# Whole first weights in order of need, key sums of the last two query groups on TensorE, and a shorter last statistic chain in an attention and feed-forward layer

## The chip, the cores and the metric

The kernel runs on the 8 NeuronCores of one Trainium2 chip, each with its own sequence of 2048 tokens and the same weights. The metric is the device time in microseconds (us) of the slowest core. The time of the kernel before is 3394.6 us, the median of 3 runs (3258.51 to 3514.51 us).

## The reference

One transformer layer with layer norms behind the sums, per core on x of 2048 tokens by 2048 channels, 16 heads of 128 and a hidden width of 5632:

```
q, k, v = proj(wq), proj(wk), proj(wv)         # x @ w.T, split into 16 heads
q, k = apply_rope(q, k, sin, cos)              # the first half of each head
att = softmax(q k^T / sqrt(128))
x = layernorm(x + (att v) @ wo.T)
gate = silu(qlinear(x, wq_gate, s_gate))       # qlinear: (w - 128) * scale
up = qlinear(x, wq_up, s_up)
x = layernorm(x + qlinear(gate * up, wq_down, s_down))
```

## The kernel before

The program is written by hand with one instruction stream per engine and semaphores between them; the order in the source is the order on the engine. Matmuls are 128x128 weights against 512 columns, in bfloat16, into eight PSUM banks of 512 columns each. Loads that convert float32 or int32 to bfloat16 are issued by GpSimd (POOL), all others by SyncE (SP); each is one DMA on its queue.

**The prologue** (L552 to L573 on TensorE) computes K, V and Q of head 0 and K of head 1. The transposed x comes in 16 loads of 512 KB (bfloat16, `xt_ld`), each with two blocks of 128 channels for half of the tokens (`hf`, 8 pairs `pr` each). The four weights `W[0]` to `W[3]` come in eight loads of half the columns (`first_w_load`, L476 to L485): four first halves, four x loads, four second halves, twelve x loads. A semaphore `wp_ld` for each set of halves lets TensorE go on when all four have landed. For each pair, TensorE then makes 16 matmuls: four weights, two blocks, two column sets of 512. So a token half takes 128 matmuls and all eight banks.

**Attention** is a loop of 512 slots `s` on every engine: `m = s // 8` is the group of 512 queries (64 groups, 4 per head), `k = s % 8` a block of 256 keys. In a slot TensorE makes two score matmuls of the next slot (L601), some matmuls of the projections of the next head (jobs, L582, `filled(s)` says how many are done before slot `s`), and two value matmuls (L630). ScalarE makes the exponentials (L732). VectorE adds the exponentials of a group into `ACC` (L861, L865) and at the end into `ACCB` (L870); TensorE multiplies that with ones (`key_sums`, L609, half a group later). From there the sums go: ScalarE copies a row (L745), SP transposes it by a DMA (L332), VectorE takes the reciprocal (L840), SP stores it (L336), SP loads it back to all partitions (L343), and VectorE scales the group's output (`y_scale`, L852). Groups 60 and 61 are scaled right into the operand of the next stage; 62 and 63 are stored (L366) and read later.

**The output projection** (L654) takes 16 token tiles `tt` of 64 matmuls, into banks 0 to 3 and 4 to 7 in turn. For each, VectorE adds x (L899, semaphore `dve_ra`), makes statistics and the negative mean over deviation, and ScalarE normalises twice (L780, L781). Tile 2 waits on TensorE for `dve_ra` of tile 0. On VectorE the scaling of groups 60 to 63 stands ahead of tile 0. ScalarE's tile 0 waits until groups 62 and 63 are stored.

**The feed-forward part** follows (L676, L682 for gate and up, L689 for down). At its end, each of the last eight token tiles goes through `evict` (L949), `add_stats` (L956, L959) and `aggregate` (L963) on VectorE, a square root on ScalarE (L802), `scale_of` (L989, L991) on VectorE and the normalisation on ScalarE (L797). `scale_of` of a tile stands behind `evict` of the next one.

## Time and profile before

| what | value |
|---|---|
| median of the runs | 3394.6 us (3258.51 to 3514.51) |
| profiled execution | 3236.97 us |
| span of its slowest core (core 4) | 3235.4 us |
| spans of all cores | 3225.5 to 3235.4 us |
| TensorE busy | 3165.0 us (98%), 14474 matmul records |
| VectorE, ScalarE, GpSimd busy | 1350.1, 866.8, 196.1 us |
| chain that ended last | TensorE 96%, DMA 3%, issue 1% |

The span runs from the first to the last instruction of a core; the execution's own time lies 1.6 us above the longest span. The rows further down are of core 4, the slowest core of this execution. The page's first slice of 81 us has TensorE busy for 5 tenths; all later slices are at 9 tenths.

### The profile page before, as it was taken

The page shows a single profiled execution, that of the slowest core. Times are in us where ns is not written, and L with a number is a line of the kernel's source. Part 1 is how long each engine was busy: PE and PEld are TensorE (multiplying, and loading weights), DVE is VectorE, ACT ScalarE, POOL GpSimd, SP SyncE. Part 2 cuts the span into 40 slices and gives each one's busy share as a digit, 9 for nine tenths or more (in the row PEclk, how much of TensorE's full clock was granted, in tenths as well). Part 3 has the DMA queues.
Part 4 walks back from the last instruction along what each step waited for, and adds up shares of the span by engine and source line. Part 5 has one row for each costly group of instructions (what it writes and reads, how often), then busy time and mean ns, then how long its engine had stood idle before and what let it go on. Part 6 is the DMA issues. An engine that isn't in the chain of part 4 may idle for free.

```text
span 3235.4 us, 40632 instructions; the slowest of 8 cores (3225.5 to 3235.4 us)
## 1 busy us (share of the span) xinstructions
PE 3165.0 (98%) x14474; PEld 1434.5 (44%) x14656; DVE 1350.1 (42%) x1871; ACT 866.8 (27%) x986; POOL 196.1 (6%) x352
## 2 busy tenths in 40 slices
PE   5999999999999989999999999999999999999998
PEld 2444444444444434444444444444444444444443
DVE  1777777777777763331111111233322211111333
ACT  0566666666666643320000000000010000000002
POOL 1000000000000000000110100000000001100000
PEclk9999999999999999999999999999999999999999
DMA  9444444433333469884444645677467656533555
GB/s 145 64 68 65 59 60 58 60 53 53 55 54 50 69 142 244 238 197 79 78 78 73 101 74 94 122 156 155 95 125 152 143 92 104 91 66 62 101 108 159
DMA packets 189060, 327.02 MB, mean 101 GB/s; under 512 B 97472, under 2 KB 113344, under 8 KB 182592
## 3 DMA queue, kind: packets, MB, share of 16 engines
q0 software_dynamic: 50112, 180.38, 35.0%
q1 hardware_dynamic: 138608, 143.51, 19.1%
q8 instruction: 122, 2.00, 0.3%
q14 instruction: 74, 0.61, 0.1%
q10 hardware_dynamic: 144, 0.52, 0.1%
HBM read 433.40 MB, written 54.39 MB: 151 GB/s over the span
## 4 chain that ended last, share of the span: by engine, by line
PE 96%; DMA 3%; issue 1%; ACT 0%; DVE 0%; POOL 0%; SPq 0%; ACTq 0%; DVEq 0%; POOLq 0%
PE PS L682 19%; PE PS L676 19%; PE PS L689 19%; PE PS L582 18%; PE PS L630 7%; PE PS L601 7%; PE PS L654 6%; PE PS L567 1%; DMA AB<-xT_c 1%; DMA AB<-AB 1%; PE PS L609 0%; ACT AB L732 0%; DMA rl_sp<-AB 0%; DMA AB<-rl_sp 0%; POOL AB L478 0%
## 5 line engine op out<-in xcount | busy, mean ns | idle before, releaser
L582 PE MATMUL PS<-AB 128*128 128x512 bf16 x2753 | 682.3, 379 | 3.7 <-ACT AB L724 0.4
L732 ACT ACTIVATE AB<-PS 128x1024 bf16<-128x1024 f32 x512 | 523.6, 1023 | 401.7 <-PE PS L601 377.2
L676 PE MATMUL PS<-AB 128*128 128x512 bf16 x2816 | 622.1, 379 | 0.0
L682 PE MATMUL PS<-AB 128*128 128x512 bf16 x2816 | 622.1, 379 | 0.0
L689 PE MATMUL PS<-AB 128*128 128x512 bf16 x2758 | 604.7, 379 | 3.1
L865 DVE TENSOR_TENSOR AB<-AB 128x1024 f32<-128x1024 f32 x384 | 468.7, 1221 | 163.8 <-ACT AB L732 158.0
L921 DVE SCALAR_TENSOR_TENSOR AB<-PS,AB 128x1024 bf16<-128x1024 f32 x88 | 113.0, 1284 | 953.0 <-PE PS L682 953.0
L789 ACT ACTIVATE AB<-PS,AB 128x1024 f32<-128x1024 f32 x88 | 98.0, 1113 | 1390.0 <-PE PS L676 1390.0
L582 PEld LDWEIGHTS PS<-AB 128*128 128x128 bf16 x2816 | 275.6, 98 | 333.2 <-issue 1.4
L682 PEld LDWEIGHTS PS<-AB 128*128 128x128 bf16 x2816 | 275.8, 98 | 332.0
L689 PEld LDWEIGHTS PS<-AB 128*128 128x128 bf16 x2816 | 275.5, 98 | 332.2
L676 PEld LDWEIGHTS PS<-AB 128*128 128x128 bf16 x2816 | 275.3, 98 | 332.5
L630 PE MATMUL PS<-AB 128*128 128x512 bf16 x1012 | 302.4, 379 | 8.1 <-ACT AB L732 3.9
L601 PE MATMUL PS<-AB 128*128 128x512 bf16 x1001 | 299.9, 379 | 1.1
L654 PE MATMUL PS<-AB 128*128 128x512 bf16 x1003 | 223.0, 382 | 7.0 <-DVE AB L899 5.9
L654 PEld LDWEIGHTS PS<-AB 128*128 128x128 bf16 x1024 | 100.7, 98 | 129.0 <-issue 10.2
L630 PEld LDWEIGHTS PS<-AB 128*128 128x128 bf16 x1024 | 99.2, 98 | 131.7 <-issue 15.5
L601 PEld LDWEIGHTS PS<-AB 128*128 128x128 bf16 x1024 | 100.2, 98 | 121.2 <-issue 0.6
L891 DVE TENSOR_SCALAR AB<-AB 128x2048 bf16<-128x2048 bf16 x88 | 58.6, 691 | 187.1 <-DMA AB<-wd_c 187.1
L509 POOL DMA_DIRECT2D AB<-wg_c x88 | 46.5, 529 | 1373.1 <-PE PS L682 1165.2
L949 DVE TENSOR_TENSOR AB<-PS,AB 128x512 f32<-128x512 f32 x64 | 44.3, 692 | 189.2 <-PE PS L689 189.2
L762 ACT CAST AB<-PS 128x512 bf16<-128x512 f32 x176 | 102.7, 583 | 3.4 <-PE PS L582 3.0
(60 smaller groups left out, 1155.6 us busy)
## 6 DMA issues: line engine op xcount, KB each, us to landing
AB<-wg_c POOLq DMA_DIRECT2D x88, 512.0 KB, 7.3
AB<-wu_c POOLq DMA_DIRECT2D x88, 512.0 KB, 9.6
AB<-wd_c POOLq DMA_DIRECT2D x88, 512.0 KB, 6.9
AB<-rl_sp SPq DMA_DIRECT2D x64, 256.0 KB, 5.9
AB<-x SPq DMA_DIRECT2D x16, 1024.0 KB, 7.0
x1f<-AB SPq DMA_DIRECT2D x16, 1024.0 KB, 9.8
AB<-x1f SPq DMA_DIRECT2D x64, 256.0 KB, 9.4
AB<-xT_c POOLq DMA_DIRECT2D x16, 512.0 KB, 50.9
```

Source lines behind the costliest of these rows:

```text
L582: mm = t.matmul(bank(6 + n % 2)[:, 0:512], W[wi % NW][:, di * 128:(di + 1) * 128], x_block(di, c), start=(di == 0), stop=(di == NDI - 1))
L601: mm = t.matmul(bank(2 * (u % 2) + kk)[:, 0:512], KT[h % 2][:, (2 * k + kk) * 128:(2 * k + kk + 1) * 128], QT[h % 2][:, (m % 4) * 512:(m % ...
L630: mm = t.matmul(bank(4 + m % 2)[:, 0:512], V[h % 2][:, (2 * k + kk) * 128:(2 * k + kk + 1) * 128], P[s % NP][:, kk * 512:(kk + 1) * 512], ...
L654: mm = t.matmul(bank((tt % 2) * 4 + c)[:, 0:512], YTB[cq % 2][:, y * 512 + (tt % 4) * 128:y * 512 + (tt % 4 + 1) * 128], WO[y][:, c * 512: ...
L676: mm = t.matmul(bank(par * 4 + c)[:, 0:512], GW[i % 3][:, di * 128:(di + 1) * 128], X1T_V[:, 4 * c:4 * c + 4, di], start=(di == 0), stop=( ...
L682: mm = t.matmul(bank(par * 4 + 2 + c)[:, 0:512], UW[i % 3][:, di * 128:(di + 1) * 128], X1T_V[:, 4 * c:4 * c + 4, di], start=(di == 0), st ...
L689: return t.matmul(bank(tt)[:, 0:512], HT[:, h2 * 1024 + tt * 128:h2 * 1024 + (tt + 1) * 128], WD[wd_buf(gi)][:, (h2 % 4) * 512:(h2 % 4 + 1 ...
L732: sc.activation(P[u % NP], bank(2 * (u % 2), 2)[:, 0:1024], AF.Exp, bias=-C_SHIFT, scale=ASCL).then_inc(act_exp, 1)
L762: sc.copy(dst, bank(6 + n % 2)[:, 0:512]).then_inc(act_job, 1)
L789: sc.activation(GS[i % 2], bank((i % 2) * 4, 2)[:, 0:1024], AF.Silu, bias=0.0, scale=SGC[:, ht:ht + 1]).then_inc(act_sil, 1)
L865: v.tensor_tensor(ACC[m % 2], ACC[m % 2], P[s % NP], AL.add).then_inc(dve_acc, 1)
L921: v.scalar_tensor_tensor(HT[:, ht * 1024:(ht + 1) * 1024], bank((i % 2) * 4 + 2, 2)[:, 0:1024], SUC[:, ht:ht + 1], GS[i % 2], AL.mult, AL. ...
```

## The change

There are four edits.

1. The four first weights are loaded whole, each with the semaphore `w_ld` of its buffer, and placed between the x loads: K and V, two x, Q, two x, K of head 1, then the rest of x. The list `PROLOGUE` sets TensorE's order: K and V with pairs 0 and 1, Q with both, K, V and Q with pairs 2 and 3, K of head 1 with pairs 0 to 3, then as before.
2. `filled(s)` is zero up to slot 3, so that the first three slots hold no projection matmuls; they are spread over the next 477 slots.
3. For groups 62 and 63 (`SUM_PE = 62`) VectorE adds nothing. TensorE multiplies the exponentials themselves with ones, two matmuls in each of the 16 last slots, into banks 6 and 7 (`l_bank`). `key_sums` of these two groups is gone. `y_scale` of 62 and 63 stands behind tile 0 and tile 1 of the output projection, and their stores stand on SP behind those tiles' transposes.
4. `scale_of` of a tile stands right behind its `aggregate`.

```
+    PROLOGUE = ([(0, (0, 1), 0), (0, (0, 1), 1), (0, (2,), 0), (0, (2,), 1), (0, (0, 1, 2), 2), (0, (0, 1, 2), 3)]
+                + [(0, (3,), pr) for pr in range(4)] + [(0, (0, 1, 2, 3), pr) for pr in range(4, 8)]
+                + [(1, (0, 1, 2, 3), pr) for pr in range(8)])
...
     def filled(s):
         if s <= 480:
-            return s * (16 * NJ - 40) // 480
+            return max(0, s - 3) * (16 * NJ - 40) // 477
...
+    def l_bank(m):
+        return bank((6 if m >= SUM_PE else 4) + m % 2)
...
-            for m in (62, 63):
-                s_.wait_ge(dve_y, m + 1)
-                s_.dma_start(out=y_sp[m // 4][:, (m % 4) * 512:(m % 4 + 1) * 512],
-                             in_=YST[m % 3]).then_inc(y_st[m % 3], 16)
...
                 if tt >= 9:
                     x1t_store(tt - 1)
+                if tt < 2:
+                    m = NM - 2 + tt
+                    s_.wait_ge(dve_y, m + 1)
+                    s_.dma_start(out=y_sp[m // 4][:, (m % 4) * 512:(m % 4 + 1) * 512],
+                                 in_=YST[m % 3]).then_inc(y_st[m % 3], 16)
...
             for i in range(NDI):
-                if i in (0, 4):
-                    for n in range(4):
-                        first_w_load(n, *W_PIECES[i // 4])
+                for wi in {0: (0, 1), 2: (2,), 4: (3,)}.get(i, ()):
+                    w_load(wi)
                 g.dma_start(out=XT[:, i * 2048:(i + 1) * 2048], in_=xT_h[i]).then_inc(xt_ld[i], 16)
...
+            for hf, which, pr in PROLOGUE:
+                t.wait_ge(xt_ld[8 * hf + pr], 16)
+                for n in which:
+                    if hf == 0 and pr == 0:
+                        t.wait_ge(w_ld[n], 16)
...
-                if k == 4 and m >= 1:
+                if k == 4 and 1 <= m <= SUM_PE:
                     key_sums(m - 1)
                 t.wait_ge(act_exp, s + 1)
+                if m >= SUM_PE:
+                    if k == 0:
+                        t.wait_ge(act_job, NJ - 1 + m - SUM_PE)
+                    for kk in range(2):
+                        mm = t.matmul(l_bank(m)[:, 0:512], ONB, P[s % NP][:, kk * 512:(kk + 1) * 512],
+                                      start=(k == 0 and kk == 0), stop=(k == 7 and kk == 1))
+                    if k == 7:
+                        mm.then_inc(pe_l, 1)
...
-                    if tt == 0 and y == 10:
-                        key_sums(NM - 1)
...
-                if tt == 0:
-                    for i in range(3):
-                        sc.wait_ge(y_st[i], y_stored(NM - 1, i))
...
-                    if k == 1:
+                    if m >= SUM_PE:
+                        pass
+                    elif k == 1:
...
-                if k == 5 and 29 <= s < 29 + 8 * NM:
+                if k == 5 and 29 <= s < 29 + 8 * (NM - 2):
                     y_scale((s - 29) // 8)
...
                 v.scalar_tensor_tensor(NMR[q], MV[q][:, 0:1], -1.0, RS[q], AL.mult, AL.mult).then_inc(dve_nm, 1)
+                if tt < 2:
+                    y_scale(NM - 2 + tt)
...
             for tt in range(8):
                 evict(7, tt)
-                if tt >= 1:
-                    scale_of(tt - 1)
                 add_stats(7, tt)
                 aggregate(7, tt)
-            scale_of(7)
+                scale_of(tt)
```

GpSimd at the start, before (L478 is a half of a weight, L485 a load of x, L474 a whole weight):

```order
L478 DMA AB<-wk_c 128x1024
L478 DMA AB<-wv_c 128x1024
L478 DMA AB<-wq_c 128x1024
L478 DMA AB<-wk_c 128x1024
L485 DMA AB<-xT_c 128x2048 x4
L478 DMA AB<-wk_c 128x1024
L478 DMA AB<-wv_c 128x1024
L478 DMA AB<-wq_c 128x1024
L478 DMA AB<-wk_c 128x1024
L485 DMA AB<-xT_c 128x2048 x12
L474 DMA AB<-wv_c 128x2048
```

And with the change (L479 is a whole weight, L484 a load of x):

```order
L479 DMA AB<-wk_c 128x2048
L479 DMA AB<-wv_c 128x2048
L484 DMA AB<-xT_c 128x2048 x2
L479 DMA AB<-wq_c 128x2048
L484 DMA AB<-xT_c 128x2048 x2
L479 DMA AB<-wk_c 128x2048
L484 DMA AB<-xT_c 128x2048 x12
L479 DMA AB<-wv_c 128x2048
```

The bytes ahead of the first and of the fifth x load are the same in both; there are four issues fewer, and every row of a weight is now one piece of 2048 columns.

VectorE at the end of attention, before (L840 reciprocal, L852 scaling, L899 the addition of tile 0, L861, L865 and L870 the key sums of group 63):

```order
L861 TENSOR_TENSOR AB<-AB 128x1024 [waits act_exp,dve_acc]
L865 TENSOR_TENSOR AB<-AB 128x1024 [waits act_exp,dve_acc] x3
L840 RECIPROCAL AB<-AB 128x4 [waits lq_ld1,rl_st1]
L865 TENSOR_TENSOR AB<-AB 128x1024 [waits act_exp,dve_acc]
L852 TENSOR_TENSOR AB<-AB 128x512 [waits act_yu,rb_ld0,pe_job]
L870 TENSOR_TENSOR AB<-AB 128x512 [waits dve_acc,pe_l]
L840 RECIPROCAL AB<-AB 128x4 [waits lq_ld0,rl_st0]
L852 TENSOR_TENSOR AB<-AB 128x512 [waits act_yu,rb_ld1,pe_job]
L852 TENSOR_TENSOR AB<-AB 128x512 [waits act_yu,rb_ld0,y_st2]
L852 TENSOR_TENSOR AB<-AB 128x512 [waits act_yu,rb_ld1,y_st0]
L899 TENSOR_TENSOR AB<-PS,AB 128x2048 [waits pe_o,x_ld0]
```

And with the change (L842 reciprocal, L854 scaling, L903 the addition of a tile):

```order
L854 TENSOR_TENSOR AB<-AB 128x512 [waits act_yu,rb_ld0,pe_job]
L842 RECIPROCAL AB<-AB 128x4 [waits lq_ld0,rl_st0]
L854 TENSOR_TENSOR AB<-AB 128x512 [waits act_yu,rb_ld1,pe_job]
L842 RECIPROCAL AB<-AB 128x4 [waits lq_ld1,rl_st1]
L903 TENSOR_TENSOR AB<-PS,AB 128x2048 [waits pe_o,x_ld0]
L906 BN_STATS AB<-AB 128x6 [waits dve_ra]
L908 BN_AGGR AB<-AB 128x2 [waits dve_st]
L912 SCALAR_TENSOR_TENSOR AB<-AB 128x1 [waits dve_rs]
L854 TENSOR_TENSOR AB<-AB 128x512 [waits act_yu,rb_ld0,y_st2]
L903 TENSOR_TENSOR AB<-PS,AB 128x2048 [waits pe_o,x_ld1]
```

The additions of the key sums are gone, and the two scalings that wait for groups 62 and 63 (`y_st2`, `y_st0`) have moved from ahead of tile 0 to behind tile 0 and tile 1. The reciprocals of both groups still stand ahead of tile 0.

## Rows read from the trace of the kernel before

**Rows 1.** Waits of TensorE over the whole span: total us, times, longest.
```profile
PE PS L567 <- DMA AB<-xT_c: 33.8, 2, 23.8
PE PS L654 <- DVE AB L899: 5.9, 1, 5.9
```

**Rows 2.** TensorE's timeline at the start: start us, us, what, [idle before].
```profile
23.81 15.78 PE L567 MATMUL PS<-AB 128*128 128x512 bf16 x63 [23.81 <-DMA AB<-xT_c]
49.54 44.30 PE L567 MATMUL PS<-AB 128*128 128x512 bf16 x188 [9.94 <-DMA AB<-xT_c]
...
96.22 0.59 PE L630 MATMUL PS<-AB 128*128 128x512 bf16 x2
...
102.69 0.59 PE L630 MATMUL PS<-AB 128*128 128x512 bf16 x2
```

**Rows 3.** Stretches of core 4: busy us (instructions), PEclk, DMA share, GB/s.
```profile
50.00:60.00 10.00, 9.95 (x36) 4.08 (x36) 0.00 (x0) 0.00 (x0) 0.00 (x0) 0.76 1.03 172
1203.10:1214.00 10.90, 10.82 (x38) 4.35 (x40) 8.29 (x15) 5.77 (x5) 0.00 (x0) 0.75 0.76 261
1214.00:1225.00 11.00, 10.95 (x51) 4.99 (x52) 4.91 (x7) 4.08 (x2) 0.00 (x0) 1.00 0.79 210
```

**Rows 4.** GpSimd's timeline, DMA issues: start us, us, what.
```profile
1.55 0.66 POOL L478 DMA_DIRECT2D AB<-wk_c  x1 [0.86 <-POOLq L92]
...
3.77 2.15 POOL L485 DMA_DIRECT2D AB<-xT_c  x4
...
7.92 6.43 POOL L485 DMA_DIRECT2D AB<-xT_c  x12
...
97.57 0.53 POOL L474 DMA_DIRECT2D AB<-wq_c  x1 [82.69 <-DMA AB<-AB]
...
99.65 0.57 POOL L493 DMA_DIRECT2D AB<-wo_T  x1
```

**Rows 5.** Issue to landing, us, of single DMAs issued at 1.55, 3.77, 5.38, 7.92.
```profile
AB<-wk_c POOLq DMA_DIRECT2D x1, 256.0 KB, 7.6
...
AB<-xT_c POOLq DMA_DIRECT2D x1, 512.0 KB, 19.9
...
AB<-xT_c POOLq DMA_DIRECT2D x1, 512.0 KB, 27.3
...
AB<-xT_c POOLq DMA_DIRECT2D x1, 512.0 KB, 41.5
```

**Rows 6.** The same for the DMAs issued at 97.57 and 99.65.
```profile
AB<-wq_c POOLq DMA_DIRECT2D x1, 512.0 KB, 6.4
...
AB<-wo_T POOLq DMA_DIRECT2D x1, 512.0 KB, 19.4
```

**Rows 7.** TensorE's timeline in the last slots of attention: start us, us, what.
```profile
1153.50 0.59 PE L630 MATMUL PS<-AB 128*128 128x512 bf16 x2 [0.87 <-ACT AB L732]
1153.93 0.59 PE L601 MATMUL PS<-AB 128*128 128x512 bf16 x2
...
1155.90 0.59 PE L630 MATMUL PS<-AB 128*128 128x512 bf16 x2 [0.30 <-ACT AB L732]
```

**Rows 8.** VectorE's timeline ahead of the output projection's first tile.
```profile
1185.99 0.18 DVE L840 RECIPROCAL AB<-AB 128x4 f32<-128x4 f32 x1 [2.02 <-DMA AB<-AB]
...
1200.69 2.28 DVE L899 TENSOR_TENSOR AB<-PS,AB 128x2048 f32<-128x2048 f32 x1
```

**Rows 9.** ScalarE's timeline at the end: normalisation of tile 6, square root of tile 7.
```profile
3223.91 2.37 ACT L797 ACTIVATE AB<-AB 128x1024 f32<-128x1024 f32 x2 [3.58 <-DVE AB L991]
3226.18 0.19 ACT L802 ACTIVATE AB<-AB 128x1 f32<-128x1 f32 x1
```

**Rows 10.** VectorE's timeline at the end: `scale_of` of tile 6, `aggregate` of tile 7.
```profile
3223.39 0.15 DVE L989 RECIPROCAL AB<-AB 128x1 f32<-128x1 f32 x1
...
3223.82 0.69 DVE L956 TENSOR_TENSOR AB<-AB 128x512 f32<-128x512 f32 x1
...
3225.41 0.26 DVE L963 BATCH_NORM_AGGREGATE AB<-AB 128x2 f32<-128x24 f32 x1
```

More of the change, by code:

```diff
@@ L25 @@
 NU = 8 * NM
+SUM_PE = NM - 2
 C_SHIFT = 24.0
@@ L204, in build_program @@
     xt_ld = [sem(f"xt_ld{i}") for i in range(NDI)]
-    wp_ld = [sem(f"wp_ld{i}") for i in range(2)]
     w_ld = [sem(f"w_ld{i}") for i in range(NW)]
@@ L254, in jobs_of @@
                 + [(h, "Q", c) for c in range(1, 4)])
-    W_PIECES = ((0, 8), (8, NDI))
-    def w_loaded(wi):
-        return 16 * (wi // NW + (1 if wi % NW == 4 else 0))
+    PROLOGUE = ([(0, (0, 1), 0), (0, (0, 1), 1), (0, (2,), 0), (0, (2,), 1), (0, (0, 1, 2), 2), (0, (0, 1, 2), 3)]
+                + [(0, (3,), pr) for pr in range(4)] + [(0, (0, 1, 2, 3), pr) for pr in range(4, 8)]
+                + [(1, (0, 1, 2, 3), pr) for pr in range(8)])
     JOBS = [j for h in range(1, NH) for j in jobs_of(h)]
@@ L474, in w_load @@
                 g.dma_start(out=W[wi % NW], in_=src[h]).then_inc(w_ld[wi % NW], 16)
-            def first_w_load(n, a, b):
-                src = (wk_h[0], wv_h[0], wq_h[0], wk_h[1])[n]
-                g.dma_start(out=W[n][:, a * 128:b * 128], in_=src[:, a * 128:b * 128]
-                            ).then_inc(wp_ld[W_PIECES.index((a, b))], 16)
             for i in range(NDI):
-                if i in (0, 4):
-                    for n in range(4):
-                        first_w_load(n, *W_PIECES[i // 4])
+                for wi in {0: (0, 1), 2: (2,), 4: (3,)}.get(i, ()):
+                    w_load(wi)
                 g.dma_start(out=XT[:, i * 2048:(i + 1) * 2048], in_=xT_h[i]).then_inc(xt_ld[i], 16)
@@ L553, in _ @@
         def _(t):
-            for hf in range(2):
-                for pr in range(8):
-                    if hf == 0 and pr in (0, 4):
-                        t.wait_ge(wp_ld[pr // 4], 16 * 4)
-                    t.wait_ge(xt_ld[8 * hf + pr], 16)
-                    for n in range(4):
-                        if hf == 1 and pr == 0:
-                            if n in (0, 2):
-                                t.wait_ge(dve_pro, n // 2 + 1)
-                            else:
-                                t.wait_ge(act_pro, n // 2 + 1)
-                        for di in (2 * pr, 2 * pr + 1):
-                            for c in range(2):
-                                mm = t.matmul(bank(2 * n + c)[:, 0:512], W[n][:, di * 128:(di + 1) * 128],
-                                              x_block(di, 2 * hf + c), start=(di == 0), stop=(di == NDI - 1))
-                        if pr == 7:
-                            mm.then_inc(pe_pro, 1)
+            for hf, which, pr in PROLOGUE:
[3 more added lines that the diff above has]
+                        t.wait_ge(w_ld[n], 16)
+                    if hf == 1 and pr == 0:
+                        if n in (0, 2):
+                            t.wait_ge(dve_pro, n // 2 + 1)
+                        else:
+                            t.wait_ge(act_pro, n // 2 + 1)
+                    for di in (2 * pr, 2 * pr + 1):
+                        for c in range(2):
+                            mm = t.matmul(bank(2 * n + c)[:, 0:512], W[n][:, di * 128:(di + 1) * 128],
+                                          x_block(di, 2 * hf + c), start=(di == 0), stop=(di == NDI - 1))
+                    if pr == 7:
+                        mm.then_inc(pe_pro, 1)
             def job_matmul(n, di):
@@ L576, in job_matmul @@
                     if c == 0:
-                        t.wait_ge(w_ld[wi % NW], w_loaded(wi))
+                        t.wait_ge(w_ld[wi % NW], 16 * (wi // NW + 1))
                     if n < 2:
@@ L608, in key_sums @@
                 t.wait_ge(dve_acc, 8 * (m + 1))
-                t.matmul(bank(4 + m % 2)[:, 0:512], ONB, ACCB[m % 2], start=True, stop=True).then_inc(pe_l, 1)
+                t.matmul(l_bank(m)[:, 0:512], ONB, ACCB[m % 2], start=True, stop=True).then_inc(pe_l, 1)
             scores(0)
@@ L730, in expo @@
                     sc.wait_ge(pe_pv, u - NP + 1)
-                    sc.wait_ge(dve_acc, 8 * mo + max(ko, 1))
+                    if mo < SUM_PE:
+                        sc.wait_ge(dve_acc, 8 * mo + max(ko, 1))
                 sc.activation(P[u % NP], bank(2 * (u % 2), 2)[:, 0:1024], AF.Exp,
@@ L744, in sums_row @@
                     sc.wait_ge(lq_ld[m % 2], 16 * (m // 2))
-                sc.copy(LROW[m % 2], bank(4 + m % 2)[0:1, 0:512]).then_inc(act_l, 1)
+                sc.copy(LROW[m % 2], l_bank(m)[0:1, 0:512]).then_inc(act_l, 1)
             expo(0)
@@ L865, in _ @@
                         v.tensor_tensor(ACC[m % 2], ACC[m % 2], P[s % NP], AL.add).then_inc(dve_acc, 1)
-                    if k == 7:
+                    if k == 7 and m < SUM_PE:
                         v.wait_ge(dve_acc, 8 * m + 7)
```

## The prediction, made before the change was timed

> **What bounds the kernel now.** I read the page first: TensorE is busy 98% of the span, and it is 96% of the chain that ended last. So time is to be had only where TensorE waits, or where it must do more. The list of TensorE's waits is next: two are long [rows 1]. It waits 33.8 us for x at the start, in two pieces (23.8 us until the first matmul, about 10 us before the fifth x load), and 5.9 us in the output projection for the addition of tile 0 on VectorE. The timeline of the start shows what lies between them: 64 matmuls (63 recorded) in 15.78 us, a gap of 9.94 us, and the other 192 in 44.30 us without a wait [rows 2]. The stretches show a second price of a gap: behind each of the two, TensorE has a mean granted clock of 0.76 or 0.75 for 10 us, a mix of 1.2 and 2.4 GHz [rows 3]. By weight loads (their records are complete) the undisturbed stretch does 52 in 11.0 us, 0.212 us each. In the 10.0 us behind the first gap there are 36 instead of 47, so 11 x 0.212 = 2.4 us are lost; behind the second, 40 instead of 51 in 10.9 us, again 2.4 us.
>
> **Why x comes late.** I place the landings by adding the time of issue [rows 4] and the time from issue to landing [rows 5]. The half of K lands at 1.55 + 7.6 = 9.15 us. The first x lands at 3.77 + 19.9 = 23.7, the fourth (issued at 5.38) at 32.7, the fifth at 7.92 + 41.5 = 49.4; TensorE starts right behind the first and the fifth. Three x loads take 9.0 us, 3.0 us each. From K's half to the first x there are 14.5 us, less 3.0 for that x: 11.5 us for three halves, 3.8 each. Between the fourth and the fifth x there are 16.7 us, less 3.0: 13.7 us for four halves, 3.4 each. So a half of 256 KB costs more than an x load of 512 KB. The trace has whole weights too: of the five loads issued together later, the first lands at 97.57 + 6.4 = 104.0 and the fifth at 99.65 + 19.4 = 119.1, so four whole loads take 15.1 us, 3.8 each [rows 4, 6].
>
> **Edit 1, the first weights.** The bytes ahead of the first and the fifth x are unchanged, but seven halves behind the first one (25.2 us) become three whole loads. A whole weight lies between 3.0 (an x load, the same shape) and 3.8 us (with other transfers beside it) [rows 5, 6]; I take 3.4. K as a whole lands somewhat later than its half, between 0 and 3.4 us; I take 0.5, since half and whole loads cost nearly the same. The first x then lands at 9.65 + 3.4 + 3.0 = 16.1, and the fifth at 9.65 + 3 x 3.4 + 5 x 3.0 = 34.9, 14.5 us earlier than today. The ends are 33.2 (3.0 and 0) and 39.0 (3.8 and 3.4).
> TensorE has 64 matmuls until then, 13.6 us at 0.212, so they fit. The last 16 wait for K of head 1, which lands 3.0 us ahead of the fifth x at 31.9: they end at 35.3, or at 38.7 with the clock at 1.2 GHz. I take 36.4. The other 192 took 44.3 us, of which 2.4 were lost to the low clock; I take 42.9, with part of that loss still there. The prologue ends at 79.3 instead of 93.84. Eleven x loads more at 3.0 us land by 67.9, and the last is needed at about 76, so x stays ahead. I subtract a microsecond because SP's transposes of V now fall among the x loads: **-13.5 us**. The ends: 16.2 + 2.4 = -18.6, and 10.4 less 3.4 for a late start, -7.0. POOL has four issues fewer; it is not waited for.
>
> **Edit 2, three empty slots.** Three slots take 102.69 - 96.22 = 6.47 us today [rows 2]. Without projection matmuls a slot takes 1.20 us (two slots in 2.40 us) [rows 7], so they end 2.9 us earlier; but 17 matmuls come back later at 0.212, 3.6 us, where TensorE has no idle time to hide them. **+0.7 us**; between 0 (no work is added) and +3.6 (the slots do not shorten).
>
> **Edit 3, the sums.** 32 matmuls are added and two taken away, behind the exponential that they read. In the last slots, TensorE waits for ScalarE, so not all of it shows. The scores start at 1153.93 [rows 7] and the value matmuls that use their exponential at 1155.90, 1.97 us later; then come the two value matmuls, 0.43 us, and the next scores of the same parity. That is the 2.40 us for two slots. With the two sums in the way it is 1.97 + 0.85 = 2.82. Eight such pairs cost 8 x 0.42 = 3.4 us; I take off 0.5 for waits on VectorE's additions, which end: **+2.9 us**. The ends are +1.2 (0.85 us more per pair, of which 2.40 - 8 x 0.212 = 0.7 are idle now) and +6.8 (all 32 matmuls at 0.212).
> Against this stands the wait in the output projection. VectorE's last reciprocal is at 1185.99, and the addition of tile 0 starts at 1200.69 only because the scalings of groups 62 and 63 stand ahead of it [rows 8]. With the change it follows the reciprocal. TensorE needs its 2.28 us to be over at 1203.1 - 5.9 = 1197.2, so it must start by 1194.9: there are 8.9 us to spare, and the sums of group 63 end earlier than today. The 5.9 us go, and the 2.4 us of low clock behind them: **-8.3 us** (at least -5.9 if the clock falls anyway). Behind the moved scaling on VectorE is the addition of tile 1, which TensorE needs a tile later; the moved stores on SP stand behind tile 0 and tile 1, and the first reader is the load of y for tile 8. POOL's wait for these stores ends with them, before its own later condition. All that costs nothing as long as the loads of the reciprocals land within a tile of 64 x 0.212 = 13.6 us; if not, it is the third rival.
>
> **Edit 4, the end.** The last square root starts at 3226.18, behind the normalisation of tile 6, which fills ScalarE from 3223.91 [rows 9]; its input is ready at 3225.41 + 0.26 = 3225.67 [rows 10]. With the change tile 6 is normalised earlier, and the two instructions ahead of the additions (3223.39 to 3223.82, 0.43 us) are gone: the root can start at about 3225.35. **-0.8 us** (0 to -1).
>
> **The sum**: -13.5 + 0.7 + 2.9 - 8.3 - 0.8 = -19.0 us. The profiled execution took 3236.97 us, 157.6 below the median of the runs shown and 21.5 below the shortest; on its scale the time is **3218 us**.
>
> **The rivals.**
> *Halves cost by bytes.* The halves were slow because weights were read, not because they were halves; a whole one then costs two halves, 6.8 us, and the fifth x lands at 49.4 as now. For: all eight cores read weights then, and the first halves share the engines with the tables. Against: the whole weights at 3.8 us [rows 6]. The prologue gives nothing: 3237.0 - 5.5 = 3231.5 us. The Trainium skill, page "DMA: Bandwidth & Descriptors", section Specifications, has transfers at line rate from 512 B on, by which a row of half a weight would be no dearer per byte than a whole one, and this edit void. The trace disagrees: 3.4 us for 256 KB against 3.0 us for 512 KB [rows 5].
> *TensorE stays at 1.2 GHz while it is fed in pieces.* Work comes in bursts of 8 to 16 matmuls with waits between; 64 matmuls at 0.424 take 27.1 us from 16.1 to 43.2, then 44.3 as today: 87.5, a gain of 6.3 instead of 13.5. Sum -11.8, 3225.2 us. For: the low clock behind each gap [rows 3]. Against: with x every 3 us the gaps are short. The Trainium skill, "TensorE: Matmul & The Clock Gate", section "HAM oscillation", describes a kernel that waits for DMA after each burst and starts every burst slow; by that rule it is this rival.
> *The wait in the output projection stays*, because the reciprocal of group 63 slips by more than 8.9 us: its row crosses the queue beside the loads of x and y. 3218.0 + 8.3 = 3226.3 us.
> *Whole weights are dearer still, and it is slower than before.* The place is the fifth x: it lands at 20.75 + 4w if a whole weight takes w. The other edits give -5.5, so it decides at 54.9, w = 8.5 us. At 10 us it is 60.8, 11.4 later: 3242.9 us. No row is near: the dearest whole load is 3.8.
>
> **How the numbers follow.** Forecast 0.64, cost by bytes 0.12, low clock 0.12, wait stays 0.07, dearer weights 0.05. The best ends together give 3236.97 - 26.5 = 3210.5, and the low end is put a little under that, at 3207. The high end takes in the first three rivals and the forecast with the 21.5 us by which the shortest run lies above the profiled execution (3239.5): 3246. The likeliest case alone spans 3210 to 3228. A difference of 2% is 65 us, about what a measurement of this kernel can tell from no change, with runs 256 us apart; no case reaches it. I leave 0.06 for faster and 0.04 for slower to a comparison that strays, and 0.90 for within 2%.
>
> **What would show it.** In the profile after: the first matmul at about 16 us, the fifth x landing near 35, no gap of 10 us, the prologue over at about 79; slots of 1.4 us at the end of attention; the addition of tile 0 right behind tile 0's last matmul and no wait of TensorE for it, with the clock full; the last square root within 0.2 us of its aggregate. I am wrong if the fifth x still lands near 49, if the matmuls of the prologue are spread at 0.42 us, or if TensorE waits for tile 0 or tile 1.

## The result, and the profile after

The changed kernel takes 3216.64 us (median of four runs, 3215.75 to 3266); the profiled execution took 3215.75 us, its slowest core 3212.6 us. Beside four runs of the kernel before, the ratio came out at 0.9864 [0.9836, 0.9893]. Run once more beside 23 runs of the kernel before it is 0.9942 [0.9927, 0.9958], 18.8 us of 3236, where 19.0 were forecast. The first comparison had only two runs of before below 3390 us, at 3258.51 and 3262.56 us, where 13 of the 23 later ones lie between 3230.74 and 3236.72, beside the profiled 3236.97. (Some executions of each of these kernels have two or more cores at a lower granted clock and last some 20 us longer or much more: the medians and stage figures below leave such runs and cores out, but the ratios of the contiguous halves, of the moved scaling and of the last kernel still hold a few that are 20 to 35 us longer.) So the kernel is faster by 0.6%, and that is clear of the interval.

TensorE's waits on core 4, the core whose waits [rows 1] shows (engine, line, what it waited for: us in total, times, longest):

```profile
PE PS L565 <- DMA AB<-xT_c: 18.2, 3, 17.0
PE PS L636 <- ACT AB L737: 2.3, 3, 1.5
PE PS L636 <- DMA AB<-AB: 2.1, 1, 2.1
PE PS L565 <- DMA AB<-wq_c: 1.4, 1, 1.4
```

The wait for x is down from 33.8 to 18.2 us, and the 5.9 us for tile 0 are gone. What is second now is ScalarE's first exponentials (the empty slots), and the V transposes of head 15 (AB<-AB).

The start on TensorE's timeline (start us, us, what, idle before), which answers to [rows 2]:

```profile
17.05 5.56 PE L565 MATMUL PS<-AB 128*128 128x512 bf16 x16 [17.05 <-DMA AB<-xT_c]
23.96 1.89 PE L565 MATMUL PS<-AB 128*128 128x512 bf16 x8 [1.35 <-DMA AB<-wq_c]
...
32.87 45.16 PE L565 MATMUL PS<-AB 128*128 128x512 bf16 x208 [0.35 <-DMA AB<-wk_c]
77.86 1.03 PE L599 MATMUL PS<-AB 128*128 128x512 bf16 x4
```

The first matmul is at 17.05 us instead of 23.81, the fifth x load lands at 35.6 us (5.84 + 29.8) instead of 49.4, the gap of 9.94 us has become gaps of about a microsecond, and from 32.87 us on TensorE runs through: 0.217 us per matmul, the full clock. The 5.56 us of the first sixteen are two paces, as two stretches show (columns as in [rows 3]):

```profile
17.00:20.45 3.45, 3.40 (x8) 1.02 (x8) 0.00 (x0) 0.00 (x0) 0.00 (x0) 1.00 0.99 156
20.65:23.00 2.35, 1.94 (x8) 0.71 (x8) 0.00 (x0) 0.00 (x0) 0.00 (x0) 1.00 1.00 169
```

The first eight take 3.4 us, 0.425 from one to the next, the pace of half the clock; the next eight take 0.215 each. The trace's own record of the clock begins at 20.8 us, so the 1.00 of the first stretch is no reading.

The output projection: VectorE's timeline at tile 0, which answers to [rows 8], and a stretch of the place that [rows 3] shows (columns as there):

```profile
1172.91 0.18 DVE L842 RECIPROCAL AB<-AB 128x4 f32<-128x4 f32 x1 [0.28 <-DMA AB<-AB]
1173.08 2.29 DVE L903 TENSOR_TENSOR AB<-PS,AB 128x2048 f32<-128x2048 f32 x1
```
```profile
1195.00:1206.00 11.00, 11.00 (x53) 5.00 (x51) 5.36 (x8) 1.07 (x3) 0.00 (x0) 1.00 1.08 255
```

Tile 0 is added right behind the last reciprocal, in time for TensorE, and the clock, 0.75 there before, is 1.00.

To place the 20 us I cut every core's span at the first and last matmuls of TensorE's lines. Means over the eight cores, us (the first column ends with the start of the prologue's last matmul):

| kernel | prologue ends | attention | output projection | feed-forward | last matmul to end | span |
|---|---|---|---|---|---|---|
| before | 92.2 | 1075.1 | 227.5 | 1823.2 | 13.3 | 3231.3 |
| after | 77.8 | 1079.3 | 221.0 | 1823.2 | 9.3 | 3210.6 |
| difference | -14.4 | +4.2 | -6.5 | 0.0 | -4.0 | -20.7 |
| forecast | -13.5 | +3.6 | -8.3 | 0 | -0.8 | -19.0 |

Three stages moved about as forecast, each by 0.6 to 1.8 us off; the end of the kernel gave five times what I gave it. On core 4, the slowest before, the output projection alone fell from 230.0 to 221.0 us. The view of the output projection's line shows how such a cut is read (duration, first and last start), here of before and of the change:

```profile
L654 PE MATMUL PS<-AB x1003: 377/379/631, 1169.2 to 1398.9; 128*128 128x512 bf16 x168
```
```profile
L658 PE MATMUL PS<-AB x1024: 379/379/379, 1156.9 to 1377.7; 128*128 128x512 bf16 x171
```

The longest matmul of 631 ns is one at half the clock; after the change there is none in the stage.

### The profile page after: what moved, and what is told of

It is laid out like the page before. It is cut to its first block, busy times and chain, and to the rows that moved or that the text cites. A ratio compares the mean times of both kernels' runs of the same rounds, so it can differ in the third digit from the quotient of the medians.

```text
span 3212.4 us, 40817 instructions; the slowest of 8 cores (3208.5 to 3212.6 us)
## 1 busy us (share of the span) xinstructions
PE 3176.1 (99%) x14686; PEld 1436.0 (45%) x14686; DVE 1332.2 (41%) x1855; ACT 869.1 (27%) x986; POOL 193.2 (6%) x348
## 4 chain that ended last, share of the span: by engine, by line
PE 98%; DMA 1%; ACT 0%; issue 0%; POOL 0%; DVE 0%; ACTq 0%; DVEq 0%; SPq 0%; POOLq 0%
PE PS L693 19%; PE PS L686 19%; PE PS L680 19%; PE PS L580 19%; PE PS L658 7%; PE PS L636 7%; PE PS L599 7%; PE PS L565 1%; DMA AB<-wk_c 1%; DMA AB<-AB 0%; PE PS L607 0%; PE PS L624 0%; ACT AB L737 0%; POOL AB L484 0%; POOL AB L479 0%
## 5 line engine op out<-in xcount | busy, mean ns | idle before, releaser
L737 ACT ACTIVATE AB<-PS 128x1024 bf16<-128x1024 f32 x512 | 524.1, 1024 | 402.4 <-PE PS L599 387.8
L869 DVE TENSOR_TENSOR AB<-AB 128x1024 f32<-128x1024 f32 x372 | 453.7, 1220 | 163.0 <-ACT AB L737 157.1
L658 PE MATMUL PS<-AB 128*128 128x512 bf16 x1024 | 221.2, 379 | 0.0
```

What stands on the lines that cost most here:

```text
L658: mm = t.matmul(bank((tt % 2) * 4 + c)[:, 0:512], YTB[cq % 2][:, y * 512 + (tt % 4) * 128:y * 512 + (tt % 4 + 1) * 128], WO[y][:, c * 512: ...
L737: sc.activation(P[u % NP], bank(2 * (u % 2), 2)[:, 0:1024], AF.Exp, bias=-C_SHIFT, scale=ASCL).then_inc(act_exp, 1)
L869: v.tensor_tensor(ACC[m % 2], ACC[m % 2], P[s % NP], AL.add).then_inc(dve_acc, 1)
```

## The experiments

For each kernel the time is the median of its runs within 0.4% of the shortest. The times come in four sets, each of another chip and with runs of the kernel before: its time is 3234.7 us (13 runs) in the first set, 3236.2 (21 runs) in the second, 3234.4 (9 runs) in the third and 3233.3 (3 runs) in the fourth. So a kernel is best compared with before of its own set. Of the code changes the main lines are shown; "..." stands for lines left out.

**The whole change again.** No edit.

> The whole change once more, in five rounds beside the kernel before. The profiles put the change at -21.2 us (3236.97 to 3215.75, 0.66%), the timed runs at -1.36% (about -44 us). Theory A: the profile of before was a quick draw; its ordinary execution is near 3258 because its two gaps of TensorE and its wait in the output projection vary from run to run (cores of one execution waited 1.5 to 5.9 us there). Then the ratio stays between 0.984 and 0.988, and the executions of before lie between 3235 and 3265. Rival B: the two timed runs of before were drawn high by chance; then the ratio comes out near 0.9934 (3215.75 / 3236.97), between 0.992 and 0.995.

Ratio 0.9942 [0.9927, 0.9958]; its runs lie at 3213.93 to 3216.17 us. It came out by rival B: the first comparison's 1.36% was two high draws of the kernel before, and its interval did not hold the later ratio. The profiles had said it rightly.

**Edit 1 alone.**

```diff
-if i in (0, 4):
-    for n in range(4):
-        first_w_load(n, *W_PIECES[i // 4])
+for wi in {0: (0, 1), 2: (2,), 4: (3,)}.get(i, ()):
+    w_load(wi)
...
```

> The kernel before with the first weights whole and in the new order, and the prologue of TensorE that goes with them; slots, sums, scalings and tail as before. Theory A: the marks of the stages hold alone: the prologue ends 15.9 us earlier (77.6 instead of 93.5 us on core 4) and everything behind it moves with it, so 3237.0 - 15.9 = 3221 us. Rival B: part of it is given back, since slots 0 to 2 are fed with projections at once and wait for rope and V transposes: attention takes 3 us more, 3224 us. Rival C (halves cost by bytes): no gain, 3237 us.

3221.9 us, ratio 0.9963 [0.9949, 0.9978]. The prologue ends at 78.0 us, 14.2 earlier, attention takes 1.5 us more. The time lies between theory A and rival B, but not for rival B's reason: from the first scores to slot 480 attention takes 1028.62 us on core 4 as in before, so slots 0 to 2 wait no longer, and the 1.5 us come in the last 32 slots. Rival C is out. The wait for tile 0 is still there on core 5, as it must be:

```profile
PE PS L558 <- DMA AB<-xT_c: 19.6, 3, 18.2
PE PS L645 <- DVE AB L890: 4.8, 1, 4.8
```

**The same halves, contiguous in DRAM.** Order, size and number of the loads are those of before; only where a half's rows lie is changed: wk_f, wv_f and wq_f hold the first weights with each half as a block of [128, 1024] of its own.

```diff
-src = (wk_h[0], wv_h[0], wq_h[0], wk_h[1])[n]
+src = (wk_f[0], wv_f[0], wq_f[0], wk_f[1])[n][a // 8]
-g.dma_start(out=W[n][:, a * 128:b * 128], in_=src[:, a * 128:b * 128]
+g.dma_start(out=W[n][:, a * 128:b * 128], in_=src
```

> The kernel before with its halves of the first weights, 256 KB each in the same order, each contiguous in DRAM: the rows of 4 KB lie behind one another instead of at a pitch of 8 KB. Theory A: a half costs nearly as much as a whole load because of its size of 4 KB per partition; the first matmul stays at 23 to 25 us and the prologue ends at 90 to 94 us. Rival B: it is the pitch in DRAM that makes the half dear; then a half costs 1.5 to 1.9 us, seven of them 12 us less, the first matmul comes near 18 us and the fifth x load 13 us earlier: prologue over near 79 us, as with whole weights.

Rival B, to the microsecond: first matmul at 17.4 us on core 4, prologue over at 78.6 us, 3222.5 us; ratio 0.9974 [0.9952, 0.9997]. Issue to landing of single loads on core 4, those issued at 1.54, 3.24 and 3.76 us:

```profile
AB<-wk_f POOLq DMA_DIRECT2D x1, 256.0 KB, 6.4
...
AB<-wk_f POOLq DMA_DIRECT2D x1, 256.0 KB, 10.8
...
AB<-xT_c POOLq DMA_DIRECT2D x1, 512.0 KB, 13.5
```

K's half lands at 7.9, the fourth half at 14.0: 2.0 us for each of three, where I read 3.8 in the trace of before. From 10 to 23 us the core's engines are busy for a share of 0.99, 1.04 and 1.01 in before, here and in the changed kernel, but move 124, 165 and 163 GB/s:

```profile
10.00:23.00 13.00, 0.00 (x0) 0.00 (x0) 0.00 (x0) 0.00 (x0) 4.88 (x10) 1.00 0.99 124
```
```profile
10.00:23.00 13.00, 5.62 (x19) 2.26 (x20) 0.00 (x0) 0.00 (x0) 4.87 (x10) 1.00 1.04 165
```
```profile
10.00:23.00 13.00, 5.51 (x16) 1.75 (x16) 0.00 (x0) 0.00 (x0) 2.77 (x6) 1.00 1.01 163
```

So it is not the piece that made the halves dear, nor their place ahead of x, but that each reads 4 KB rows of float32 at a pitch of 8 KB. A contiguous half costs 2.0 us, an x load 3.2, a strided half as much as a whole load. It is not the place of the weights in DRAM either: the changed kernel reads the same tensors whole from where they were, and moves as much as the contiguous halves do. Which part of the memory makes the pitch dear no run shows. The rule of the Trainium skill that the prediction weighed ("DMA: Bandwidth & Descriptors", Specifications), line rate from 512 B on, comes near for the contiguous halves (2.0 us for 256 KB against 3.2 for 512) and fails for the strided ones, though both have rows far over its 512 B.

**Edit 3 alone, and half of it.** First the whole edit on the kernel before; then only the scaling and its stores moved, with the sums on VectorE as before. The part that the second leaves out:

```diff
+if m >= SUM_PE:
+    if k == 0:
+        t.wait_ge(act_job, NJ - 1 + m - SUM_PE)
+    for kk in range(2):
+        mm = t.matmul(l_bank(m)[:, 0:512], ONB, P[s % NP][:, kk * 512:(kk + 1) * 512],
+                      start=(k == 0 and kk == 0), stop=(k == 7 and kk == 1))
```

> The kernel before with edit 3 alone: key sums of groups 62 and 63 on TensorE, their scaling behind tiles 0 and 1. Theory A: the last slots take 2.82 instead of 2.40 us per two, +3.0 us in attention; no wait for tile 0 and no low clock behind it, -8.9 us in the output projection of the slowest core; together -5.9 us, 3231 us. Rival B: the wait of 5.9 us was the slack of the slowest core only (another core waited 1.5 us); the gain in the slowest core is then below 2 us, 3235 us or more. Rival C: without the earlier prologue the two sums run into another wait and cost all 32 matmuls, +6.8 instead of +3.0: 3235 us as well, but then with slots of over 3.2 us per two.

3229.4 us, ratio 0.9977 [0.9959, 0.9995]: theory A in time and in the wait. Output projection 221.0 us on all cores, attention 1076.3 (+1.2, where +3.0 were expected), and, not expected, 10.6 us at the end instead of 13.3.

```diff
-if k == 5 and 29 <= s < 29 + 8 * NM:
+if k == 5 and 29 <= s < 29 + 8 * (NM - 2):
     y_scale((s - 29) // 8)
...
+if tt < 2:               # behind tiles 0 and 1
+    y_scale(NM - 2 + tt)
```

> The kernel before with half of edit 3: the scaling of groups 62 and 63 and its stores behind tiles 0 and 1, while their key sums stay on VectorE. Theory A: the move of the scaling alone takes the wait away. In the trace of before the last reciprocal is at 1185.99 us and tile 0's addition had to start by 1194.9 us to cost nothing, so the sums need not be hurried: output projection 221.0 us on every core as with the whole edit, attention as before (1074 to 1076 us), 3236.3 - 8.5 = 3228 us, 2 to 3 us less than the whole edit 3 (3230.6 us measured). Rival B: both halves are needed, because with the sums on VectorE the last reciprocal slips behind the tile's deadline; the output projection then keeps a wait of 2 us or more: 3230 to 3236 us.

3226.2 us, 10.0 less than before, where the whole edit was 5.3 less than before of its set; theory A. (Its ratio, 0.9996 [0.9967, 1.0025], is one of the three named with the result, and by it alone no gain would be shown: four of its runs lie at 3252.68 to 3256.98 us, seven at 3225.45 to 3228.45.) Output projection 221.2 us, attention 1074.8, end 10.0. VectorE of core 5:

```profile
1177.14 0.17 DVE L838 RECIPROCAL AB<-AB 128x4 f32<-128x4 f32 x1
1177.66 2.29 DVE L897 TENSOR_TENSOR AB<-PS,AB 128x2048 f32<-128x2048 f32 x1 [0.35 <-PE PS L655]
```

The last reciprocal is in time without the sums on TensorE: the addition waits for the matmuls, not the other way round. The slots tell the price of the sums. In the whole edit the sums of a slot and of the next but one start 2.83 us apart (first fence, 1150.23 to 1153.06, core 5); without them the value matmuls of such slots start 2.40 apart (second, 1151.95 to 1154.35, core 5):

```profile
1150.23 0.59 PE L631 MATMUL PS<-AB 128*128 128x512 bf16 x2 [0.25 <-ACT AB L744]
...
1153.06 0.59 PE L631 MATMUL PS<-AB 128*128 128x512 bf16 x2
```
```profile
1151.95 0.59 PE L631 MATMUL PS<-AB 128*128 128x512 bf16 x2 [0.21 <-ACT AB L733]
...
1154.35 0.59 PE L631 MATMUL PS<-AB 128*128 128x512 bf16 x2
```

(L631 is the line of the sums in the first kernel and of the value matmuls in the second; each comes once a slot.) That is the 2.82 of the prediction. But 2.40 is the shortest pair of before and not its mean: by TensorE's weight loads, from slot 496 to the output projection it takes 22.1 us with the sums on every core, and in before 19.4 us on two cores, 21.9 on four and 20.0 to 20.5 on two. Where TensorE waits there already, the sums fill the wait. The half of the edit that moves work to TensorE is a loss even so: 1.5 us in the stage. The times differ by 3.2 us, or 4.7 beside before of each set, which is more than the stages show.

**Edit 2 undone.**

```diff
-return max(0, s - 3) * (16 * NJ - 40) // 477
+return s * (16 * NJ - 40) // 480
```

> The changed kernel with edit 2 undone: projection matmuls from slot 0 on, as before. Theory A: the three empty slots cost what they gave or more: they end 2.1 us sooner (4.33 instead of 6.47 us) and the 17 matmuls come back at 3.6 us, so without them the attention stage is 1.5 us shorter and the kernel takes 3214.5 us. Rival B: in the new order slots 0 to 2 would wait (rope and the V transposes are later against the earlier prologue; the kernel with edit 1 alone showed waits of up to 2.3 us for ScalarE's first exponentials there), and the gap brings the low clock: 3 us longer, 3219 us.

3216.4 us, ratio 0.9941 [0.9928, 0.9953]: no difference in the times from the changed kernel (3215.4 and 3216.5 us in its two sets). In the stage, attention is 1.3 to 1.5 us shorter (1078.0 against 1079.3 and 1079.5), as theory A has it; the times do not resolve that much. The trace does. These are TensorE's first scores and its value matmuls of slot 480 on core 4, in before, with the change and with edit 2 undone:

```profile
93.67 1.03 PE L601 MATMUL PS<-AB 128*128 128x512 bf16 x4
...
1122.29 0.59 PE L630 MATMUL PS<-AB 128*128 128x512 bf16 x2
```
```profile
77.86 1.03 PE L599 MATMUL PS<-AB 128*128 128x512 bf16 x4
...
1108.22 0.59 PE L636 MATMUL PS<-AB 128*128 128x512 bf16 x2
```
```profile
77.51 1.03 PE L599 MATMUL PS<-AB 128*128 128x512 bf16 x4
...
1106.13 0.59 PE L636 MATMUL PS<-AB 128*128 128x512 bf16 x2
```

They are 1028.62, 1030.36 and 1028.62 us apart, and within 0.1 us the same on every core: the empty slots cost 1.74 us. Rival B is out. The wait of 2.3 us that it takes from edit 1 alone is not in slots 0 to 2 there, but at 1136.7 us on core 4, among the last slots.

**Edit 4 alone.**

```diff
 for tt in range(8):
     evict(7, tt)
-    if tt >= 1:
-        scale_of(tt - 1)
     add_stats(7, tt)
     aggregate(7, tt)
-scale_of(7)
+    scale_of(tt)
```

> The kernel before with edit 4 alone: each tail scale at once behind its aggregate. The forecast was -0.8 us from the last square root; the profiles show -3.8 us from the last matmul to the end of the span. Theory A: the edit gives all of it, by letting the normalisations and the output stores of tiles 0 to 6 start earlier so that the queue is empty when the last one is issued: last matmul to end 9.3 us instead of 13.1, 3233 us. Rival B: the edit gives only 0.8 us, and the rest is spread between executions of the last store: 12 us or more from the last matmul to the end, 3236 us.

3234.0 us, ratio 0.9998 [0.9987, 1.0009]; from the last matmul to the end 11.6 us on the mean, 1.7 less. Neither theory: from VectorE's last eviction to ScalarE's last normalisation it is 4.21 us in before (first fence, core 4, from the views of the two engines) and 3.57 here (second), 0.64 less, which is the forecast's term:

```profile
3222.78 0.69 DVE L949 TENSOR_TENSOR AB<-PS,AB 128x512 f32<-128x512 f32 x1 [3.15 <-PE PS L689]
...
3226.99 1.24 ACT L797 ACTIVATE AB<-AB 128x1024 f32<-128x1024 f32 x1 [0.62 <-DVE AB L991]
```
```profile
3218.26 0.69 DVE L949 TENSOR_TENSOR AB<-PS,AB 128x512 f32<-128x512 f32 x1 [2.57 <-PE PS L689]
...
3221.83 1.24 ACT L797 ACTIVATE AB<-AB 128x1024 f32<-128x1024 f32 x1 [0.62 <-DVE AB L991]
```

Most of what is left of the 4 us is in the last store's issue on ScalarE's queue, which takes 3.59 us in before, 3.19 here and 0.37 after the change (core 4 of each, in this order):

```profile
3228.60 3.59 ACTq L806 DMA_DIRECT2D out<-AB  x1
```
```profile
3223.43 3.19 ACTq L806 DMA_DIRECT2D out<-AB  x1
```
```profile
3206.39 0.37 ACTq L808 DMA_DIRECT2D out<-AB  x1
```

**A longer program for ScalarE.** In before, one microsecond inside that issue (3230.4 to 3231.4 us, core 4) holds a packet of an instruction queue (first line); over the span that queue has 74 packets in before and 73 after (second line; kind of queue: packets, MB, share):

```profile
q14 instruction: 1, 0.01, 4.1%
```
```profile
q14 instruction: 73, 0.60, 0.1%
```

Edit 3 takes instructions out of ScalarE's program, the waits for VectorE's sums and those for the stores. To test it alone I made the program longer, in the kernel before:

```diff
+for _i in range(40):
+    sc.wait_ge(pe_pro, 2)
 for hf in range(2):
```

> The kernel before with 40 waits more at the head of ScalarE's program, all on a semaphore that is up already, and nothing else. In before, in the kernel with edit 1 alone and in the one with edit 4 alone the last store's issue on ScalarE takes 3.2 to 4.7 us, with a packet of the instruction queue in the middle of it; with edit 3 alone and with the whole change it takes 0.38 us, with no such packet, and the instruction queue carries 73 packets instead of 74. Theory A: edit 3 has shortened ScalarE's program by some instructions, so that a block of code no longer ends right before that issue. Padding moves the end of the block away from it too: issue 0.4 us, last matmul to end of span 10 to 11.4 us instead of 12.1 to 14.4, about -2.5 us: 3233.8 us. Rival B: it is the traffic or the order of the stores that edit 3 changed; then the issue stays at 3.2 us or more, 3236 us.

Theory A for the end. The same store, with nothing else changed there, takes 0.38 us on all eight cores:

```profile
3227.74 0.38 ACTq L808 DMA_DIRECT2D out<-AB  x1
```

From the last matmul to the end it is 10.9 us instead of 13.3. The time is 3236.1 us and not the 3233.8 expected, ratio 0.9990 [0.9967, 1.0013]: the 40 waits themselves cost 2.5 us in the prologue (94.7 instead of 92.2; TensorE waits 2.1 us for ScalarE there). The queue has 74 packets as in before, but none of them in the issue. The whole edit 3 and the moved scaling alone, which has only the three waits for the stores fewer in ScalarE's program, take 0.37 or 0.38 us on all cores as well; edit 1 alone, edit 4 alone and the contiguous halves take 3.2 us or more on every core, with a packet in it each time. So the reading is that a block of ScalarE's code ended right ahead of its last instruction, and that fetching the next cost 3 us with nothing to hide it; what the packet brings the trace does not say. The Trainium skill, "Runtime: NRT & Kernel Launch", section "Instruction fetch mechanics", has an engine's code come in blocks and the crossing mostly hidden. The trace agrees on blocks (0.61 MB in 74 packets) and shows a crossing that, by this reading, is not hidden, 3.2 to 4.6 us over the cores of before against 0.38.

**Better than both?** With the runs so far: edit 1, the scaling moved, edit 4; no sums on TensorE, no empty slots; and head 15 with its V projections ahead of K2 and K3.

```diff
-return ([(h, "K", c) for c in range(4)] + [(h, "Q", 0)] + [(h, "V", c) for c in range(4)]
+if h == NH - 1:
+    return ([(h, "K", 0), (h, "K", 1), (h, "Q", 0)] + [(h, "V", c) for c in range(4)]
+            + [(h, "K", 2), (h, "K", 3)] + [(h, "Q", c) for c in range(1, 4)])
...
```

> What the runs so far say is worth keeping, and one step more: the first weights whole (edit 1), the scaling of groups 62 and 63 behind tiles 0 and 1 with their key sums on VectorE, no empty slots, each tail scale at once; and for head 15 the projections in the order K0 K1 Q0 V0 to V3 K2 K3, so that its V transposes are over before they are needed. Theory A, against the changed kernel's 3216 us: the sums on TensorE gave nothing and cost 3 us, the empty slots cost 1.4 us, and the wait for the V transposes of head 15 costs 2 to 4 us and a stretch of low clock (1.7 us): attention 1071 us instead of 1079, the other stages as in the changed kernel, 3208 us. Rival B: the V transposes land as late as before because other transfers hold them up, or K2 and K3 come too late in their place: attention 1075 us, 3212 us. Rival C: with the earlier prologue the last reciprocal slips and tile 0 waits again: output projection 223 us or more.

3211.01 to 3212.63 us in three runs; ratio 0.9934 [0.9916, 0.9952]. Attention took 1077 us, not 1071: a miss, which the next kernel's trace explains (TensorE's longest wait for the exponentials is 4.6 to 5.7 us here too). The output projection, at 221.2 us, puts rival C out. The next kernel adds two steps at the start:

```diff
+s_.wait_ge(xt_ld[4], 16)                  # SP, ahead of the tables
+v.memset(P[0], 0.0).then_inc(warm, 1)     # VectorE, first
+for _i in range(52):                      # TensorE, ahead of the prologue
+    t.matmul(bank(7)[:, 0:512], P[0][:, 0:128], P[0][:, 512:1024], start=True, stop=True)
```

> The kernel best_a with two steps at the start: the five tables on SP are loaded only once the fifth x load has landed, and TensorE runs 52 matmuls on a zeroed tile while it waits for the first x. Theory A: the tables' 0.57 MB stood ahead of x and cost about 3 us, so that the first x matmul is at 14 to 15 us instead of 17 to 18; and the first 16 matmuls, which took 5.6 us behind an idle engine, take 3.4 to 3.9 us at the full clock. TensorE is then bound by its loads until the fourth weight (32.9 us), which comes 3 us sooner too: the prologue ends 3 to 4 us earlier, 3204.5 us in all. Rival B (low clock counts for nothing here): the first 16 matmuls are faster but wait for wq and x just the same; only the loads' 3 us are gained, and none of it if the tables moved beside x anyway: 3205 to 3208 us. Rival C: rope waits for its late tables and slots 0 to 2 wait for rope: the prologue's gain comes back as waits in attention, 3208 us or more.

3211.4 us, ratio 0.9931 [0.9918, 0.9945]; prologue over at 77.2 us, 0.6 earlier than after the change. The time alone fits rival C, but not its reason: up to slot 480 attention takes the same 1028.62 us on core 4. In kind it is nearest to rival B, with less than its loads' 3 us. The first x lands at 14.6 us on core 4 (2.73 + 11.9), as theory A has it, but the zeros hold TensorE until 16.5: its first matmul on x is only 1.3 us earlier than after the change (16.2 us on the mean), at the full pace, and then it waits for wq, x and K of head 1 again. In attention, the wait for the V transposes is gone, but VectorE waits for a row of reciprocals instead:

```profile
1133.37 0.69 DVE L850 TENSOR_TENSOR AB<-AB 128x512 bf16<-128x512 f32 x1 [6.15 <-DMA AB<-rl_sp]
```

and TensorE behind it for 5.4 us (core 0; 3.6 to 6.0 over the cores). With the order of head 15 as in the change again:

> The kernel best_b with the projections of head 15 in the changed kernel's order again. In best_b the wait for the V transposes is gone, but TensorE stands still for 5.4 us a few slots later, because VectorE waits 6.2 us for the reciprocals of a key sum (a row on the same crowded DMA engines), and attention took 1077 us where 1071 were expected. Theory A: the new order of head 15 only traded one wait for the other; without it the wait for the V transposes is back (2 to 4 us) and the late one is gone, attention 1075 us (1079.4 of the changed kernel less 1.4 for the slots and 3.0 for the sums), 3210 us. Rival B: the late wait does not come from that order but from the sums of the last groups on VectorE beside the loads of wo; then it stays, the V transposes are waited for as well, and attention takes 1079 us or more, 3214 us.

3210.1 us (3209.70 to 3213.78), attention 1076.3 us: between the two, nearer to theory A; the wait for the transposes is back (2.9 and 4.7 us on cores 0 and 4), the late one is gone. Its ratio, 0.9889 [0.9837, 0.9941], is one of the three named with the result and too good, since three of its runs of before lie at 3256.73 to 3262.34. Beside the three others (3233.3 us) it is 23 us less, where the changed kernel is 19.3 less than before of its set: some 4 us better than the change. It is the shortest of these kernels, though by only 1 to 2 us over the two ahead of it, and by less beside before of each set. Its start on core 0, with 51 of the 52 matmuls on zeros recorded:

```profile
2.40 14.11 PE L551 MATMUL PS<-AB 128*128 128x512 bf16 x51 [2.40 <-DVE AB L818]
16.35 1.89 PE L564 MATMUL PS<-AB 128*128 128x512 bf16 x8
18.98 1.89 PE L564 MATMUL PS<-AB 128*128 128x512 bf16 x8 [0.74 <-DMA AB<-xT_c]
22.30 1.89 PE L564 MATMUL PS<-AB 128*128 128x512 bf16 x8 [1.43 <-DMA AB<-wq_c]
```

Eight matmuls take 1.89 us here from the first x on; after the change the first eight took 3.4.

## Why the prediction was right, and where it was wrong

**The time** was right: 3218 us forecast, 3216.64 measured, a ratio of 0.9941 (3218 / 3236.97) against 0.9942. That it is so near is in part luck: in the stages the end gave 3.2 us more than forecast and the prologue 0.9 more, the output projection 1.8 less, and attention cost 0.6 more.

**What a measurement can tell** was wrong, and it is the step of the prediction that failed: "a difference of 2% is 65 us, about what a measurement of this kernel can tell from no change, with runs 256 us apart". The 256 us are the spread of all runs, and the longest ones are of the kind named with the result, as far as later runs show. Thirteen of 23 runs of before lie within 6 us, those of the changed kernel within 3, and 23 runs against 6 give an interval of 0.15% to each side, 5 us. The 19 us of the sum were four times that, so by my own sum "faster" was the likeliest outcome; I left it 0.06 and put 0.90 on "within 2%", as if nothing smaller could show.

**In the sum**, the term that was most mis-sized is the end of the kernel: -0.8 forecast, -4.0 measured, because the instructions that edit 3 takes from ScalarE were costed at nothing.

**Edit 1** (-13.5): -14.2 in the prologue, of which 1.5 come back in attention, -12.8 in the times. The landings hold: K at 9.4 us (9.65 forecast), the first x at 16.8 (16.1), K of head 1 at 32.7 (31.9). The reason was half wrong. I read that a half costs as much as an x load twice its size and took a cost by piece from it; the contiguous halves show that the pitch did it. Both give the same price for a whole weight, so the number survived, by luck. The order of need adds less than 1 us: 78.6 us with contiguous halves in the old order, 77.8 with the change. The rival of a cost by bytes is right for contiguous pieces and wrong in what it concluded, since whole weights are contiguous. The rival of the low clock is out: it cost the 1.7 us by which the first eight matmuls were slow, not 7, and with pieces every 3 us and gaps of 0.2 to 1.4 us the later ones ran at 0.215 us.

**Edit 2** (+0.7): +1.74 by slot 480, +1.3 to +1.5 in the stage's mean. The three slots end 2.1 us sooner, not 2.9, because TensorE waits for the first exponential and the third (1.52 and 0.51 us on core 4), and the 17 matmuls come back in full (3.9 us by slot 480, 3.6 forecast). Behind the scores at 77.86 us stand:

```profile
80.41 0.59 PE L636 MATMUL PS<-AB 128*128 128x512 bf16 x2 [1.52 <-ACT AB L737]
...
82.81 0.59 PE L636 MATMUL PS<-AB 128*128 128x512 bf16 x2 [0.51 <-ACT AB L737]
...
84.75 0.59 PE L636 MATMUL PS<-AB 128*128 128x512 bf16 x2
```

The last of these is 6.89 us behind the scores; in before it was 9.02 (93.67 above, 102.69 in [rows 2]).

**Edit 3, the sums** (+2.9): the pair of slots at 2.8 us was exact, but the pair of 2.40 from which I reckoned was the best case; +1.2 us remain in the stage's mean, the low end of my range. That nothing is got for it was in my figures, 8.9 us to spare, and I did not draw it.

**Edit 3, the wait** (-8.3): -9.0 on the core that I read, -6.5 on the mean, since the eight cores of before waited 1.5 to 5.9 us. Nothing else took its place; the loads of the reciprocals were in time.

**Edit 4** (-0.8): -0.64 for the root, as worked out. **The end as a whole** gave -4.0, because with edit 3 the last store's issue takes 0.37 us instead of 3.2 to 4.6; that a boundary of ScalarE's code moved away from it is the reading that the longer program bears out.

Three slips change nothing: the best ends of the terms add up to 26.7 and not 26.5; the last rival's 20.75 + 4w puts the fifth x 0.5 us earlier at w = 3.4 than the sum does; and two of the later slices of the page of before are at 8 tenths, not all at 9.

**Open:** attention after the change is 4.2 us longer, of which the slots and the sums explain some 3. Edit 1 alone adds 1.5, all of it in the last 32 slots. The V transposes of head 15 fall there: TensorE waited for them 0.3 to 5.2 us over the cores with edit 1 alone (2.8 on the mean), and 0.6 to 3.3 in before (2.0). The contiguous halves, whose prologue is as short, do not show the 1.5 us (attention 1075.1), so it is not the earlier start alone. Why the wait is longer I have not settled, and one execution of each may not be enough to say that it is.

## What to carry to other kernels

Before a load is called dear by its size, look at how its rows lie in DRAM: the same bytes as blocks of their own cost half here. When a wait is cured by two moves at once, try each; here the cheap one did all, and the other cost 1.5 us in the stage. A gain of 0.6% is clear where most runs agree within 0.2%; judge what a measurement can tell from those, not from the spread of all runs.

## What the runs showed of the hardware

- A strided load (4 KB rows at 8 KB pitch) took 3.8 us for 256 KB against 2.0 for the same bytes as a block of their own, with the DMA engines as busy; the core moved 124 against 165 GB/s, eight cores reading at once.
- A DMA issue of 0.38 us at the end of ScalarE's program took 3.2 to 4.6 us where a packet of an instruction queue fell into it, on all eight cores alike; 40 waits more at the head of that program took the packet out of it.
- A TensorE that was idle before the first x took 0.425 us per matmul for the first eight and 0.215 from the ninth on, though the granted clock is shown as 1.00 in both stretches; fed with work on zeros for 14 us it took 0.215 from the first one on (8 in 1.89 us, the end of the last counted in).
